# Rounds of four pairs and nine singles in a routed-experts stage, and a last stage with statistics by tile

## What was changed

A body becomes one list of 4 pairs and 9 singles (13 entries, 17 pages), split into 7 and 6 entries only for the picking of weights and destinations. The number of bodies comes from the pairs over 4 and the singles over 9, and stays one plus an even number. Only the first 7 entries' pages are loaded ahead of the stage; the others are loaded at its start. The gate product follows the turning by two entries and the down product by four (before one and two), with 4 banks for turned pages and 7 buffers behind them. In the last stage a tile's statistics are taken as soon as it is added, and the last batch is normalised half by ScalarE and half by VectorE, with a store from each of two queues.

```diff
-PAIRS, ONES = 2, 5
-PAIRED = (False, True, False, False, True, False, False)
+PAIRS, ONES = 4, 9
+PAIRED = (False, True, False, False, True, False, False, False, True, False, False, True, False)
+RING_E = PAIRS + ONES
+PAGES_E = 2 * PAIRS + ONES
+ENTRIES_OF = (range(0, 7), range(7, RING_E))
+PAGES_OF = (slice(0, 9), slice(9, PAGES_E))
 HALVES = 2
-RING_E = HALVES * ENTRIES
-PAGES_E = HALVES * SLOTS
...
-            for h in range(HALVES):
-                for j in range(ENTRIES):
-                    tables.load_rows(sp, pool, h * ENTRIES + j, listed[h][1])
+            for j in ENTRIES_OF[0]:
+                tables.load_rows(sp, pool, j, listed[1])
...
-do(nc.vector.tensor_scalar(last_i[:, 0:1], pairs_to[:, EXPERTS - 1:], float(PAIRS * HALVES - 1), None, ALU.add))
-do(nc.vector.tensor_scalar(last_i[:, 1:2], odds_to[:, EXPERTS - 1:], float(ONES * HALVES - 1), 205.0,
+do(nc.vector.tensor_scalar(last_i[:, 0:1], pairs_to[:, EXPERTS - 1:], float(PAIRS - 1), None, ALU.add))
+do(nc.vector.tensor_scalar(last_i[:, 1:2], odds_to[:, EXPERTS - 1:], float(ONES - 1), 57.0,
                                                ALU.add, ALU.mult))
...
-                    do(nc.vector.tensor_scalar(last_i[:, 1:2], last_i[:, 1:2], 11, None, ALU.arith_shift_right))
+                    do(nc.vector.tensor_scalar(last_i[:, 1:2], last_i[:, 1:2], 9, None, ALU.arith_shift_right))
...
+    GATE_LAG, DOWN_LAG = 2, 4
+    XT_RING = 7
+    X_BANKS, G_BANKS, Y_BANKS = 4, 2, 2
...
-        XT, G = sb("e_xt", [P, 2, DC * 2 * P]), sb("e_g", [P, 2, 2 * P])
-        psX, psG, psY = (ctx.enter_context(nc.psum_tensor(f"e_ps{n}", [P, 2, S], F32)) for n in "xgy")
+        XT, G = sb("e_xt", [P, XT_RING, DC * 2 * P]), sb("e_g", [P, XT_RING, 2 * P])
+        psX, psG, psY = (ctx.enter_context(nc.psum_tensor(f"e_ps{n}", [P, banks, S], F32))
+                         for n, banks in (("x", X_BANKS), ("g", G_BANKS), ("y", Y_BANKS)))
...
+                if at.slot == 0:
+                    listed[0] = tables.body(body(at))
                 if at.first(RING_E):
+                    if h > 0:
+                        tables.load_rows(sp, pool, at.slot, listed[0][1])
                     return
...
-                f = at.back(1)
+                f = at.back(GATE_LAG)
...
-                f = at.back(2)
+                f = at.back(DOWN_LAG)
...
+            half = slice(TT // 2, TT)
+            sp.wait_ge(finished, TT // 2)
+            sp.dma_start(out[B - 1].rearrange("(t p) d -> p t d", p=P)[:, half],
+                         Y[:, (B - 1) % RING, half]).then_inc(ended, 16)
+            sp.wait_ge(ended, 16)
...
-                normalize(nc, Y[:, r], H[:, r], y[:, r], shift[:, r], normed)
-                act.wait_ge(normed, TT * (b + 1))
-                act.dma_start(out[b].rearrange("(t p) d -> p t d", p=P), Y[:, r]).then_inc(stored[r], 16)
+                own = range(TT if b < B - 1 else TT // 2)
+                for t in own:
+                    nc.scalar.activation(Y[:, r, t], H[:, r, t], ACT.Identity, scale=y[:, r, t:t + 1],
+                                         bias=shift[:, r, t:t + 1]).then_inc(normed, 1)
...
+                    if t:
+                        dve.wait_ge(added, TT * b + t)
+                        measure(nc, o, H[:, r], st, t - 1)
...
-                statistics(nc, o, H[:, r], st, mv, v, y[:, r], shift[:, r], t4[:],
-                           lambda t: dve.wait_ge(added, TT * b + t + 1))
+                dve.wait_ge(added, TT * (b + 1))
+                measure(nc, o, H[:, r], st, TT - 1)
+                scale_and_shift(nc, o, st, mv, v, y[:, r], shift[:, r], t4[:])
                 dve.sem_inc(measured, 1)
+            r = (B - 1) % RING
+            dve.wait_ge(stored[r], 16 * (B // RING - 1))
+            for t in range(TT // 2, TT):
+                nc.vector.tensor_scalar(Y[:, r, t], H[:, r, t], y[:, r, t:t + 1], shift[:, r, t:t + 1],
+                                        ALU.mult, ALU.add).then_inc(finished, 1)
```

More of the change, by code:

```diff
@@ L53, with first_page @@
 BIG = float(1 << 20)
-PAIRS, ONES = 2, 5
-ENTRIES = PAIRS + ONES
-SLOTS = 2 * PAIRS + ONES
-PAIRED = (False, True, False, False, True, False, False)
-LISTED = 16
+PAIRS, ONES = 4, 9
+PAIRED = (False, True, False, False, True, False, False, False, True, False, False, True, False)
+RING_E = PAIRS + ONES
+PAGES_E = 2 * PAIRS + ONES
+HALVES = 2
+ENTRIES_OF = (range(0, 7), range(7, RING_E))
+PAGES_OF = (slice(0, 9), slice(9, PAGES_E))
 PAGES = EXPERTS + UNITS
-HALVES = 2
-RING_E = HALVES * ENTRIES
-PAGES_E = HALVES * SLOTS
+LISTED = RING_E + PAGES_E
 BODIES = 33
-COLUMN = tuple(sum(PAIRED[:j]) if PAIRED[j] else PAIRS + j - sum(PAIRED[:j]) for j in range(ENTRIES))
-PLACE_OF = tuple(2 * c if c < PAIRS else PAIRS + c for c in COLUMN)
+COLUMN = tuple(sum(PAIRED[:j]) if PAIRED[j] else PAIRS + j - sum(PAIRED[:j]) for j in range(RING_E))
+def first_page(j):
+    h = j >= ENTRIES_OF[1].start
+    own = ENTRIES_OF[h]
+    pairs = sum(PAIRED[own.start:own.stop])
+    nth = sum(PAIRED[own.start:j])
+    return PAGES_OF[h].start + (2 * nth if PAIRED[j] else 2 * pairs + j - own.start - nth)
+PLACE_OF = tuple(first_page(j) for j in range(RING_E))
 LN_EPS = 1e-5
@@ L535, with measure, scale_and_shift @@
 MAGIC = float(0x5F3759DF)
+def measure(nc, o, h, st, i):
+    o.do(nc.vector.bn_stats(st[:, i], h[:, i]))
 def statistics(nc, o, h, st, mv, v, y, shift, t, ready):
-    y, shift = y[:, 0:TT], shift[:, 0:TT]
     for i in range(TT):
         ready(i)
-        o.do(nc.vector.bn_stats(st[:, i], h[:, i]))
+        measure(nc, o, h, st, i)
+    scale_and_shift(nc, o, st, mv, v, y, shift, t)
+def scale_and_shift(nc, o, st, mv, v, y, shift, t):
+    y, shift = y[:, 0:TT], shift[:, 0:TT]
     o.hold()
@@ L720, in _ @@
             sp.wait_ge(tables_done, 1)
-            listed = [tables.half(h) for h in range(HALVES)]
-            for h in range(HALVES):
-                for j in range(ENTRIES):
-                    tables.load_weights(sp, w, h * ENTRIES + j, listed[h][0][COLUMN[j]])
+            listed = tables.body(0)
+            for j in range(RING_E):
+                tables.load_weights(sp, w, j, listed[0][COLUMN[j]])
             for r in range(2):
@@ L1267, in fill_tables @@
                     dve.wait_ge(tables_spread, 1)
-                    halves = EXPERTS // ONES
+                    full = -(-EXPERTS // ONES)
                     in_pairs = lambda i: ps[:, 2, i * P:(i + 1) * P].rearrange("p (h a) -> p h a", a=PAIRS)
-                    alone = lambda i: ps[:, 3, i * P:i * P + EXPERTS].rearrange("p (h a) -> p h a", a=ONES)
-                    both = tables.entry[:, 0:P // PAIRS, ENTRIES:ENTRIES + 2 * PAIRS].rearrange("p h (a k) -> p h a k", k=2)
+                    alone = lambda i: ps[:, 3, i * P:i * P + full * ONES].rearrange("p (h a) -> p h a", a=ONES)
@@ L1272, in fill_tables @@
                     do(nc.vector.tensor_copy(tables.entry[:, 0:P // PAIRS, 0:PAIRS], in_pairs(0)))
-                    do(nc.vector.tensor_copy(tables.entry[:, 0:halves, PAIRS:ENTRIES], alone(0)))
+                    do(nc.vector.tensor_copy(tables.entry[:, 0:full, PAIRS:RING_E], alone(0)))
                     for i in range(2):
-                        do(nc.vector.tensor_copy(both[:, :, :, i], in_pairs(1 + i)))
-                    do(nc.vector.tensor_copy(tables.entry[:, 0:halves, ENTRIES + 2 * PAIRS:], alone(2)))
@@ L1277, in fill_tables @@
[L1277 to L1281, removed]
+                        at = RING_E + i * PAIRS
@@ new lines, in fill_tables @@
+                        do(nc.vector.tensor_copy(tables.entry[:, 0:P // PAIRS, at:at + PAIRS], in_pairs(1 + i)))
+                    do(nc.vector.tensor_copy(tables.entry[:, 0:full, RING_E + 2 * PAIRS:], alone(2)))
+                    pairs_to_here = ones_to_here = 0
+                    for h in range(HALVES):
+                        own, first = ENTRIES_OF[h], PAGES_OF[h].start
+                        pairs_here = sum(PAIRED[own.start:own.stop])
+                        ones_here = len(own) - pairs_here
+                        names = tables.expert[:, 0:P // PAIRS, first:first + 2 * pairs_here].rearrange("p h (a k) -> p h a k", k=2)
+                        for i in range(2):
+                            do(nc.vector.tensor_scalar(names[:, :, :, i], in_pairs(0)[:, :, pairs_to_here:pairs_to_here + pairs_here],
+                                                       -1.0, float(EXPERTS), ALU.mult, ALU.add))
+                        do(nc.vector.tensor_scalar(tables.expert[:, 0:full, first + 2 * pairs_here:PAGES_OF[h].stop],
+                                                   alone(0)[:, :, ones_to_here:ones_to_here + ones_here],
+                                                   -1.0, float(EXPERTS), ALU.mult, ALU.add))
+                        pairs_to_here, ones_to_here = pairs_to_here + pairs_here, ones_to_here + ones_here
@@ L1380, in __init__ @@
         sb = lambda n, s, d: ctx.enter_context(nc.sbuf_tensor(n, s, d))
```

(151 more changed lines are left out.)

## The program it belongs to

```python
def reference(x, ctx, ...):                       # x, ctx: 4 x 512 x 256, f32
    x = layernorm(x + attention(x))               # 16 heads of 16
    x = layernorm(x + cross_attention(x, ctx))    # per batch of 512 tokens
    return layernorm(x + ffn(x))

def ffn(hidden):                                  # 2048 tokens, 160 experts, 8 chosen for each token
    probs = sigmoid(x @ router_w.T + expert_bias)
    top_w, top_idx = top_k(probs, 8)
    top_w = top_w / (sum(top_w) + 1e-9) * 2.5
    combine[token, top_idx] = top_w
    h1 = silu(einsum('th,eih->eti', x, w_gate))   # hidden 256, inner 128
    routed = einsum('eti,ehi->th', h1 * combine, w_down)
    return routed + silu(x @ w_gate_shared.T) @ w_down_shared.T
```

## Baseline

| | |
|---|---|
| Time of the profiled execution | 960.34 us (span 958.5 us) |
| TensorE busy | 795.6 us (83%) |
| VectorE busy | 505.0 us (53%) |
| ScalarE busy | 431.4 us (45%) |
| GpSimd busy | 381.6 us (40%) |
| 182 loads of an expert's weights | 256.0 KB each |
| 234 loads of a page of rows | 140.0 KB each |
| 234 sends of a page's contributions | 227.8 us busy on GpSimd |
| mean transfer rate | 228 GB/s |

### One profiled run, no edit

One profiled execution on the slowest core, in us unless ns is written; L12 is line 12 of the kernel. 1 busy time (PEld: TensorE's weight loads), 2 busy tenths in 40 slices (PEclk: granted clock), 3 DMA queues, 4 the chain that ended last, 5 costly groups with the idle time before them and its releaser, 6 DMA issues. The chain is left out here.

```text
span 958.5 us, 16403 instructions
## 1 busy us (share of the span) xinstructions
PE 795.6 (83%) x4010; PEld 529.2 (55%) x4010; DVE 505.0 (53%) x1284; ACT 431.4 (45%) x914; POOL 381.6 (40%) x380
## 2 busy tenths in 40 slices
PE   7999999999986898979898112998889898988495
PEld 4443334333324474747465012887778787877384
DVE  1687787787703247575765931433343333333075
ACT  2347677777762434261612000655555555555011
POOL 9000000000000000376676771777777777777300
PEclk9999999999996997999989655999999999999698
DMA  6899777877561010233222256999999999996594
GB/s 243 317 311 301 284 257 249 284 268 237 225 207 46 28 61 23 95 137 119 84 102 103 96 211 202 323 309 317 328 330 327 332 325 336 337 339 208 199 424 187
DMA packets 114624, 218.32 MB, mean 228 GB/s; under 512 B 28759, under 2 KB 61057, under 8 KB 108304
## 3 DMA queue, kind: packets, MB, share of 16 engines
q1 hardware_dynamic: 95088, 180.44, 55.7%
q0 software_dynamic: 17376, 35.20, 9.9%
q10 hardware_dynamic: 2112, 2.10, 0.6%
HBM read 128.63 MB, written 102.89 MB: 242 GB/s over the span
## 5 line engine op out<-in xcount | busy, mean ns | idle before, releaser
L1583 POOL DMA_INDIRECT contributions<-e_y,e_dest x234 | 227.8, 973 | 89.4 <-issue 54.6
L1709 POOL DMA_INDIRECT row_pool<-rows,places x128 | 131.3, 1026 | 160.3 <-issue 136.4
L1549 DVE COPY e_xt<-e_psx 128x256 f32<-128x256 f32 (+1 forms) x182 | 91.0, 500 | 158.1 <-PE e_psx L1492 152.6
L500 DVE TENSOR_REDUCE a_mx<-a_psS 128x2 f32<-128x1024 f32 x128 | 152.0, 1218 | 32.3 <-PE a_psS L323 32.2
L1503 PE MATMUL e_psg<-e_xt,e_w 128*128 128x128 f32 (+1 forms) x728 | 137.5, 313 | 34.7 <-DVE e_xt L1549 28.1
L458 ACT ACTIVATE a_e<-a_psT 128x512 f32<-128x512 f32 x256 | 137.8, 596 | 53.9 <-PE a_psT L353 51.5
L1512 PE MATMUL e_psy<-e_w,e_g 128*128 128x256 f32 x468 | 132.3, 384 | 0.0
L1563 ACT ACTIVATE e_g<-e_psg 128x128 f32<-128x128 f32 (+1 forms) x182 | 56.0, 308 | 168.8 <-PE e_psg L1503 164.5
L1503 PEld LDWEIGHTS e_psg<-e_xt,e_w 128*128 128x128 f32 x728 | 105.5, 194 | 43.2 <-DVE e_xt L1549 33.3
L1570 ACT ACTIVATE e_y<-e_psy,e_weight 128x256 f32<-128x256 f32 x234 | 105.2, 472 | 46.7 <-PE e_psy L1512 39.7
L1492 PE MATMUL e_psx<-m_c,rows 128*128 128x128 f32 x468 | 82.0, 276 | 35.0 <-PEq L627 35.0
(11 more groups left out here) (258 smaller groups left out, 935.4 us busy)
## 6 DMA issues: line engine op xcount, KB each, us to landing
e_w<-w SPq DMA_DIRECT2D x182, 256.0 KB, 3.5
row_pool<-fill SPq DMA_DIRECT2D x32, 1260.0 KB, 7.3
rows<-row_pool SPq DMA_DIRECT2D x234, 140.0 KB, 3.2
c_c<-contributions SPq DMA_DIRECT2D x16, 1024.0 KB, 15.8
a_k<-k_parts SPq DMA_DIRECT2D x64, 128.0 KB, 3.3
a_q<-q_parts SPq DMA_DIRECT2D x32, 128.0 KB, 4.1
a_q<-q_parts SPq DMA_DIRECT2D x64, 64.0 KB, 3.4
contributions<-e_y,e_dest POOLq DMA_INDIRECT x234
```

The lines of the kernel that those rows point to most:

```text
L500: nc.vector.tensor_reduce(mx[:, at.slot, qt, 2 * DH * pair::HALF], psS[:, pair], AX, ALU.max).then_inc(maxed, 1)
L1549: nc.vector.tensor_copy(XT[:, at.k % 2, 0:n], psX[:, at.k % 2, 0:n]).then_inc(xt_done, 1)
L1583: nc.gpsimd.indirect_dma_start(out=contrib, out_offset=bass.IndirectOffsetOnAxis(ap=dest[:, page(f) + k:page(f) + k + 1], axis=0), in_=Y[: ...
L1709: nc.gpsimd.indirect_dma_start(out=pool, out_offset=bass.IndirectOffsetOnAxis(ap=place[:, b, t, k:k + 1], axis=0), in_=rows[:, b, t], in_o ...
```

## Timing with the edit

Change in run time: +1.5%.

The changed kernel takes 975.87 us (median of 7 runs, 972.73 to 978.74) against 960.40 us for the kernel before (median of 8): ratio 1.0153, 95% interval 1.0129 to 1.0177. It is slower by about 15 us, where 941.5 us was forecast. The profiled execution took 973.91 us (span 972.1 us).

The account below looks back on a forecast made before the run. The prediction took GpSimd's sends, 1.276 us apart, to bound the experts' stage, with transfers close behind. It summed 960.7 - 16.6 (sends) - 0.5 (start) - 2.0 (last stage) = 941.6 us, and predicted 941.5 us, range 936 to 949.

Parts of the forecast that it names:

- Thirteen bodies and 221 pages: Experts' stage: pairs need 13 bodies, the singles fit into 117 places, so 221 pages remain, 13 sends fewer than 234.
- GpSimd sets the pace, so the stage shrinks by 13 sends of 1.276 us, and nothing overtakes it: Experts' stage: GpSimd's sends start 1.276 us apart; weights, pages and TensorE's work shrink 6 to 7%; gain 16.6 us.
- Size of the gain: Experts' stage: 13 fewer sends at 1.276 us each were to save 16.6 us.
- The deeper lag: Start of the experts' stage: two more entries delay the first send by about 2 to 3 us.
- Fewer page loads ahead of the stage: Before the first turn: 8 of 17 page loads, some 0.38 us each on SyncE, leave the way, saving about 3 us.
- The last stage: Last batch: normalisations shared with VectorE save 1.0 us, three statistics moved ahead of the last tile about 1 us.
- The strongest way to the slower side: Experts' stage: more than 117 singles force 15 bodies, 255 pages, 26.8 us more, about 985 us; slower overall had chance 0.12.

## Looking back

### Why the prediction was wrong

The main cause of the measured outcome is the read of a body's list into SyncE's registers. The change made one list of 30 integers per body out of two of 16, without padding, so each second row starts 8 B off a multiple of 16 B. Those reads take 6.6 to 7.1 us, the others 2.2 to 2.7 us, and each read of before took about 1.0 us. SyncE starts no load while it reads: the longest reads lie in pauses of about 8 us. With the rows 32 integers apart and nothing else changed, every read took 2.1 to 2.7 us and the kernel 947.5 us instead of 975.9 us. The six long reads of the loop exceed six short ones by 41.0 - 14.6 = 26.4 us; 28 us came back, and in the traces the stretch from first to last send shrank by 26.9 us, from 312.7 to 285.8 us. The kernel before, with its rows 18 integers apart instead of 16, read for 3.6 to 4.3 us at each second half and took 999.7 instead of 962.1 us.

- *Thirteen bodies and 221 pages.* Right: 221 sends against 234.
- *GpSimd sets the pace, so the stage shrinks by 13 sends of 1.276 us, and nothing overtakes it.* This is the step that failed. SyncE was looked at only for the cost of starting loads; the list that it reads between them was put at nothing, though the change replaces that read. The loop's reads, behind the first body's, summed to 55.7 us against 25.2 us before; with rows of 32 integers they sum to 27.4 us. The claim that GpSimd paces the stage also hid how little slack lay behind it: the transfers' share of time was 0.98 over the stretch 600 to 860 us of the kernel before. What the reads grew by was hardly caught up: 26.4 us of longer reads cost 28 us in the changed kernel, and 35 us of them cost 37.6 us in the kernel before with its rows 18 integers apart. In the changed kernel the share fell to 0.88 and the sends came 1.421 us apart; with rows of 32 integers it was 0.96, and 1.299 us.
- *Size of the gain.* With rows of 32 integers, first to last send is 285.8 us against 298.1 us: the term that was put at 16.6 us is worth 12.3 us. The sends stay 1.299 us apart where 1.276 us was forecast, with the transfers at 0.96; what holds them back by the rest was not tried.
- *The deeper lag.* It was put at 2 to 3 us of delay for the first send. That send moved from 5.7 us after the first turn to 7.4 us, but with the lags of before it comes no sooner, at 7.5 us: there ScalarE waits for the picking of weights, which the change starts an entry later. With the lags of before the changed kernel took 972.4 us, and with rows of 32 integers as well 947.2 us, the same as with those rows alone (947.5 us). So the lag is not the cause of the loss.
- *Fewer page loads ahead of the stage.* More than the 3 us forecast: from the last scatter of rows to the first turn it is 8.6 us instead of 13.4 us, 4.8 us less. The forecast took 8 loads at 0.38 us; 9 are gone (18 stood ahead before, 9 now), and they start 0.53 us apart.
- *The last stage.* Right, about 2 us: alone in the kernel before it brought 1.8 us (960.04 against 961.86, by its interval just clear of nothing), and in the traces 52.4 us against 54.9 us from first matmul to end.
- *Not foreseen: a late begin of the last stage.* With the changed experts' stage ahead of it, the last stage begins 9.5 us after its first load is started, 4.5 us before. It stays at 9.5 us with the old last stage put back, and also with the lags of before, and at 4.4 us with the new last stage behind the old experts' stage. What holds the engines back there is GpSimd: its drain ahead of the barrier of the stages takes 9.05 us, where it took 1.53 us before and SyncE's loads came last; all engines start together when it ends. Why the drain takes longer behind the changed experts' stage is open. Those 5 us, and the 4 us missing from the sends, less what the start gained, account for most of the 6 us by which even the kernel with rows of 32 integers stays above the forecast (947.5 against 941.6 us).

Near the two prices of the read the Trainium skill has a figure: "Runtime: NRT & Kernel Launch", section "Instruction fetch mechanics", puts a TENSOR_LOAD at about 200 ns for each register even in bulk. That page speaks of loads of registers from HBM, and the reads here are from SBUF. Only the rows that start 8 B off come near its figure, 7.0 us / 30 = 233 ns and 3.9 us / 16 = 244 ns; from a multiple of 16 B it is 2.23 us / 30 = 74 ns and 0.97 us / 16 = 61 ns. The page says nothing of the start address, and the measurement decides.

The strongest way to the slower side was put as 15 bodies and 985 us. The kernel did get slower, but not in that way: the bodies stayed 13.

### What to carry to other kernels

When an engine that starts loads also reads addresses from a table, cost that read like a transfer: it stops every load behind it. Keep the rows of such a table at multiples of 16 B, and pad when the row's length changes: two integers of padding were worth 28 us here. Where the transfers are near a share of 1.00, as they were here, do not count on the lead of a ring to hide a pause of the loads; here nearly all of it was added to the time. And look at what the engines do ahead of a barrier: here the drain of one engine held a whole stage back by 5 us.

### What the runs showed of the hardware that was not expected

- A read of integers from SBUF into SyncE's registers costs three to four times as much when its first value lies 8 B off a multiple of 16 B: 0.97 to 1.3 us against 3.6 to 4.3 us for 16 values, 2.1 to 2.7 us against 6.6 to 7.1 us for 30. Starts at every multiple of 16 B that occurred were fast. That four values come in one step there and one value in a step otherwise would fit the reads of 16 values (0.97 us / 4 and 3.9 us / 16 are both 0.24 us) and less well those of 30 (2.23 us / 8 is 0.28 us, 7.0 us / 30 is 0.23 us); it is a guess that was not tried.
- Longer pauses in the starting of loads cost about what they grew by, although rings of 13 and 14 entries lay between the loads and their use: 35 us of longer reads cost 37.6 us, 26.4 us cost 28 us.
- GpSimd's drain ahead of a barrier took 9.05 us behind the changed experts' stage and 1.53 us behind the old one, the same to 0.01 us in each of five and of three runs; it is not explained.
